# Three more input tiles transposed by DMA, loads and transposes on one queue, and a three-operation refining step

**Profile.** The page is one execution under the profiler, slowest core; times in us unless marked ns, Lnnn a source line. Parts: engine busy times, 40 slices in busy tenths (PEclk is TensorE's granted clock), DMA queues, the critical chain, the costliest instruction groups (busy, mean ns, idle before and its releaser), DMA issues.

```text
span 593.2 us, 7817 instructions; the slowest of 8 cores (592.5 to 593.2 us)
## 1 busy us (share of the span) xinstructions
PE 583.0 (98%) x3012; PEld 283.2 (48%) x3012; DVE 163.3 (28%) x272; ACT 138.7 (23%) x239; POOL 70.3 (12%) x111
## 2 busy tenths in 40 slices
PE   6899999999999999999999999999999999999998
PEld 5754474544444444444444444444444444444444
DVE  5678044443003021211212030303121221203033
ACT  2565550100330302122120303030212112130300
POOL 8034000796200000000000000000000000000000
PEclk9999999999999999999999999999999999999999
DMA  8995768740592002804500072090000000212034
GB/s 174 253 319 108 93 122 101 117 69 0 73 174 38 0 2 27 101 15 53 90 1 0 1 97 46 2 141 1 2 0 1 0 1 1 90 54 106 36 124 161
DMA packets 26420, 41.42 MB, mean 70 GB/s; under 512 B 9616, under 2 KB 9872, under 8 KB 26384
## 3 DMA queue, kind: packets, MB, share of 16 engines
q0 software_dynamic: 12752, 29.36, 29.1%
q1 hardware_dynamic: 13632, 11.56, 6.6%
HBM read 51.40 MB, written 8.39 MB: 101 GB/s over the span
## 4 chain that ended last, share of the span: by engine, by line
PE 96%; DMA 3%; POOL 1%; issue 0%; DVE 0%; DVEq 0%; POOLq 0%
PE pb L350 37%; PE pb L331 37%; PE pb L312 9%; PE pb L274 9%; DMA win_sb<-wint 3%; PE pb L294 2%; PE pb L258 0%; POOL acc L174 0%; POOL win_sb L177 0%; DVE acc L476 0%; POOL i L183 0%; DVEq L475 0%; POOLq L77 0%
## 5 line engine op out<-in xcount | busy, mean ns | idle before, releaser
L350 PE MATMUL pb<-w2p,hid 128*128 128x512 bf16 (+1 forms) x1032 | 223.5, 377 | 0.0
L331 PE MATMUL pb<-xn,w1p 128*128 128x512 bf16 x1024 | 223.5, 379 | 0.0
L476 DVE TENSOR_TENSOR acc<-pb,acc 128x512 f32<-128x512 f32 x129 | 88.6, 687 | 353.1 <-PE pb L350 353.1
L564 ACT ACTIVATE hid<-pb,small_sb 128x512 bf16<-128x512 f32 x128 | 88.0, 687 | 368.6 <-PE pb L331 368.6
L350 PEld LDWEIGHTS pb<-w2p,hid 128*128 128x128 bf16 x1032 | 101.1, 98 | 120.1
L331 PEld LDWEIGHTS pb<-xn,w1p 128*128 128x128 bf16 x1024 | 100.0, 98 | 121.0
L274 PE MATMUL pb<-win_sb,xn 128*128 128x512 bf16 (+1 forms) x336 | 60.8, 338 | 1.9 <-ACT xn L492 0.9
L312 PE MATMUL pb<-wout_sb,att 128*128 128x512 bf16 x256 | 55.6, 379 | 0.0
L274 PEld LDWEIGHTS pb<-win_sb,xn 128*128 128x128 bf16 x336 | 32.2, 98 | 27.4 <-issue 2.7
L312 PEld LDWEIGHTS pb<-wout_sb,att 128*128 128x128 bf16 x256 | 25.0, 98 | 29.8
L241 POOL TENSOR_TENSOR acc<-acc,b_sb 128x1024 f32<-128x1024 f32 x16 | 37.2, 2348 | 6.1 <-DVE acc L445 6.1
(11 more groups left out here) (40 smaller groups left out, 88.7 us busy)
## 6 DMA issues: line engine op xcount, KB each, us to landing
w1p<-w POOLq DMA_DIRECT2D x4, 2048.0 KB, 25.7
w2p<-w POOLq DMA_DIRECT2D x4, 2048.0 KB, 19.5
out<-acc SPq DMA_DIRECT2D x31, 256.0 KB, 2.0
acc<-xp POOLq DMA_DIRECT2D x15, 512.0 KB, 24.4
win_sb<-wint POOLq DMA_DIRECT2D x4, 512.0 KB, 15.4
wout_sb<-woutt POOLq DMA_DIRECT2D x1, 2048.0 KB, 17.2
acc<-xp SPq DMA_DIRECT2D x1, 512.0 KB, 4.1
xh<-xp POOLq DMA_DIRECT2D x1, 512.0 KB, 31.9
```

The costliest lines, as they stand in the source:

```text
L331: mm = pe.matmul(pb[4 + g1 % 4][:, :], w1p[p % 2][:, col:col + 128], xn[:, dc * TOK + c * 512:dc * TOK + (c + 1) * 512], start=(dc == 0), ...
L350: mm = pe.matmul(pb[g2 % 4][:, 0:n], hid[i % 2][:, b * 512 + tt * 128:b * 512 + (tt + 1) * 128], w2p[p % 2][:, b * 1024 + col:b * 1024 + c ...
L476: v.tensor_tensor(dst, pb[g2 % 4][:, 0:n], dst, op=ALU.add).then_inc(s_fin, 1)
L564: sc.activation(hid[i % 2][:, b * 512:(b + 1) * 512], pb[4 + g1 % 4][:, :], AF.Relu, bias=small_sb[:, blk:blk + 1]).then_inc(s_relu, 1)
```

**Starting point.**

| | us |
|---|---|
| median of 3 runs | 595.67 (595.39 to 596.65) |
| profiled execution | 594.79 |
| its span on the slowest core | 593.2 (all cores 592.5 to 593.2) |
| TensorE matmuls busy | 583.0 (98%) |
| VectorE busy | 163.3 (28%) |
| ScalarE busy | 138.7 (23%) |
| GpSimd busy | 70.3 (12%) |
| chain that ended last | TensorE 96%, DMA 3%, GpSimd 1% |

**Computes.**

```python
xn = layernorm(x)                                  # over the last axis, eps 1e-5
v  = (xn @ input_weights.T) in 8 heads of 128
attended[h, q] = sum_k gauss_h(k - q) * v[h, k]    # fixed Gaussian weights, no softmax
x  = x + attended @ output_weight.T + relu(xn @ w1 + b1) @ w2 + b2    # w1: 1024 x 4096
```

**Patch.** The TensorE transposes of tiles 6, 7 and 8, with the copies behind them, give way to DMA transposes on SP's queue. The loads of tiles 10 to 16 and of the small table move from GpSimd's place, or from ahead, to SP's queue between the transposes, and SP no longer waits for the last load before the first transpose. The refining step is written with -0.5 folded into the first operation and `(q + 1.5) * r` as the last: three operations on GpSimd for five, and on VectorE the variance is handed to ScalarE one operation earlier. The places on ScalarE where the first estimate of tiles 9, 13 and 16 is made (the list `ROOT_BEHIND`) move by one eviction.

```diff
--- before.py
+++ after.py
@@ -46,7 +46,10 @@
           (0, 512, 256), (1, 512, 256), (2, 512, 256), (3, 0, 256), (3, 256, 256), (3, 512, 256),
           (0, 768, 256), (1, 768, 256), (2, 768, 256), (3, 768, 256)]
 
-XT = 9
+
+XT = 6
+LX = 10
+LOADS_BEHIND = {6: (10,), 7: (11, 12), 8: (13, 14), 9: (15,), 10: (16,)}
 
 NP = 5
 NSLOT = 6
@@ -65,7 +68,7 @@
 
 
 
-ROOT_BEHIND = {16: 7, 17: 8, 19: 9, 20: 10, 21: 11, 22: 12, 23: 13, 25: 14, 26: 15, 27: 16}
+ROOT_BEHIND = {16: 7, 17: 8, 18: 9, 20: 10, 21: 11, 22: 12, 24: 13, 25: 14, 26: 15, 28: 16}
 
 
 def groups_of(t):
@@ -149,14 +152,15 @@
         @block.sync
         def _(sync):
             sync.dma_start(xin(0)[:, :], xp[0:128, :]).then_inc(s_x[0], 16)
-            sync.wait_ge(s_x[6], 16)
-            sync.dma_start(small_sb[:, :], small[:, :]).then_inc(s_small, 16)
-            sync.wait_ge(s_x[NT - 1], 16)
             for t in range(XT, NT):
                 sync.wait_ge(s_xn, t + 1)
                 sync.dma_start_transpose(
                     xn.rearrange("p (c n) -> p c n", c=8)[:, :, t * 128:(t + 1) * 128],
                     xntm[t % NSLOT][:, :]).then_inc(s_xd[t - XT], 16)
+                for u in LOADS_BEHIND.get(t, ()):
+                    sync.dma_start(xin(u)[:, :], xp[u * 128:(u + 1) * 128, :]).then_inc(s_x[u], 16)
+                if t == 10:
+                    sync.dma_start(small_sb[:, :], small[:, :]).then_inc(s_small, 16)
             sync.wait_ge(s_wout, 16)
             sync.dma_start(b2_sb[:, :], b2t[:, :]).then_inc(s_b2, 16)
 
@@ -188,7 +192,7 @@
             load_win(2)
             load_x(4)
             load_win(3)
-            for t in range(5, NT):
+            for t in range(5, LX):
                 load_x(t)
 
             g.iota(g0[:, :], pattern=[[-1, GW]], base=REACH[3], channel_multiplier=1,
@@ -197,18 +201,15 @@
             def root(t):
 
                 r, q, ve1 = rs[:, t:t + 1], nw[:, t:t + 1], ve[:, t:t + 1]
+
+                done = 2 * (t - NP)
                 g.wait_ge(s_r0, t + 1)
-
-                done = 4 * (t - NP)
-                g.tensor_scalar(ve1, mv[:, 2 * t + 1:2 * t + 2], float(np.float32(EPS)), None,
-                                op0=ALU.add).then_inc(s_step, 1)
-                g.tensor_tensor(q, r, r, op=ALU.mult).then_inc(s_step, 1)
+                g.tensor_scalar(ve1, mv[:, 2 * t + 1:2 * t + 2], float(np.float32(EPS)), -0.5,
+                                op0=ALU.add, op1=ALU.mult).then_inc(s_step, 1)
+                g.wait_ge(s_step, done + 1)
+                g.tensor_scalar(q, ve1, r, r, op0=ALU.mult, op1=ALU.mult).then_inc(s_step, 1)
                 g.wait_ge(s_step, done + 2)
-                g.tensor_tensor(q, q, ve1, op=ALU.mult).then_inc(s_step, 1)
-                g.wait_ge(s_step, done + 3)
-                g.tensor_scalar(q, q, -0.5, 1.5, op0=ALU.mult, op1=ALU.add).then_inc(s_step, 1)
-                g.wait_ge(s_step, done + 4)
-                g.tensor_tensor(r, r, q, op=ALU.mult).then_inc(s_root, 1)
+                g.tensor_scalar(r, q, 1.5, r, op0=ALU.add, op1=ALU.mult).then_inc(s_root, 1)
 
             for t in range(NP, NT):
                 root(t)
@@ -404,25 +405,22 @@
                 v.bn_stats(st6[t % 2][:, 0:6], xin(t)[:, 0:512])
                 v.bn_stats(st6[t % 2][:, 6:12], xin(t)[:, 512:1024])
                 v.drain()
-                if t >= NP:
-                    v.bn_aggr(mv[:, 2 * t:2 * t + 2], st6[t % 2][:, :]).then_inc(s_var, 1)
-                    return
-                v.bn_aggr(mv[:, 2 * t:2 * t + 2], st6[t % 2][:, :])
-                v.drain()
-                v.tensor_scalar(ve[:, t:t + 1], mv[:, 2 * t + 1:2 * t + 2], float(np.float32(EPS)),
-                                None, op0=ALU.add).then_inc(s_var, 1)
+                v.bn_aggr(mv[:, 2 * t:2 * t + 2], st6[t % 2][:, :]).then_inc(s_var, 1)
 
             def normalise(t):
                 r, q = rs[:, t:t + 1], nw[:, t:t + 1]
                 if t >= NP:
                     v.wait_ge(s_root, t - NP + 1)
                 else:
+
+                    v.drain()
+                    v.tensor_scalar(ve[:, t:t + 1], mv[:, 2 * t + 1:2 * t + 2], float(np.float32(EPS)), -0.5,
+                                    op0=ALU.add, op1=ALU.mult)
+                    v.drain()
                     v.wait_ge(s_r0, t + 1)
-                    v.scalar_tensor_tensor(q, r, ve[:, t:t + 1], r, op0=ALU.mult, op1=ALU.mult)
+                    v.tensor_scalar(q, ve[:, t:t + 1], r, r, op0=ALU.mult, op1=ALU.mult)
                     v.drain()
-                    v.tensor_scalar(q, q, -0.5, 1.5, op0=ALU.mult, op1=ALU.add)
-                    v.drain()
-                    v.tensor_mul(r, r, q)
+                    v.tensor_scalar(r, q, 1.5, r, op0=ALU.add, op1=ALU.mult)
                     v.drain()
                 if NSLOT <= t < XT + NSLOT:
                     v.wait_ge(s_xt, t - NSLOT + 1)
@@ -480,10 +478,7 @@
             def rstd(t):
                 r = rs[:, t:t + 1]
                 sc.wait_ge(s_var, t + 1)
-                if t >= NP:
-                    sc.activation(r, mv[:, 2 * t + 1:2 * t + 2], AF.Ln, bias=eps_sb[:, 0:1])
-                else:
-                    sc.activation(r, ve[:, t:t + 1], AF.Ln)
+                sc.activation(r, mv[:, 2 * t + 1:2 * t + 2], AF.Ln, bias=eps_sb[:, 0:1])
                 sc.drain()
                 sc.activation(r, r, AF.Exp, scale=-0.5).then_inc(s_r0, 1)
```

**Estimate beforehand.** TensorE was taken to bound the kernel where the change acts; three spared transposes, 1.35 us, with little or no wait and nothing counted for the rest, took 595.67 us to 594.4 us, a gain of 0.21%, range 593.8 to 597.2 us.

**Effect.** Change in run time: +0.58%.

The changed kernel takes 598.92 us (median of 6 runs, 598.59 to 600.57) against 595.70 us: 1.0058 times the time of before, 95% interval 1.0042 to 1.0073. That is 3.2 us slower, where 1.3 us faster was forecast. A few executions fall in a slower state of the chip (one of before, at 624.11 us, and two of one experiment, near 653 us); the ratios and their intervals leave these out.

What follows compares the result with a forecast made beforehand.

Steps and rivals of the forecast that it cites:

- TensorE bounds the stage: From the matmuls at 22.82 us TensorE runs without a gap, so work spared behind that point shortens the end.
- three of its transposes, 0.45 us each: Transposes of tiles 6, 7 and 8 taken off TensorE: 0.45 us each, 1.35 us spared in all.
- the shorter refining step: On engines that TensorE doesn't wait for at this place; nothing counted for it.
- The step that failed: SP's queue until tile 9: four transposes and five loads, 13.1 us from 35.5 us, plus 1.8 us latency; landing at 50.5 us.
- the loads behind a transpose: On SP's queue, each load of 512 KB takes 1.54 us of all DMA engines at 340 GB/s.
- 3.62 us per tile: Behind tile 6, whose values begin at 39.9 us, TensorE needs a tile every 3.62 us.
- the margin of 0.2 us: Tile 9's transpose lands at 50.5 us and is needed at 50.7 us, so it just fits.
- The named danger: Without overlap on SP's queue, 3.2 us per transpose: tile 9 lands at 56.0 us, TensorE waits 5.3 us, kernel 599.6 us.
- all slower outcomes: Whole kernel slower by over 0.2%: chance 0.25.
- The strongest rival: Experiments' theory: with loads on GpSimd's queue, tile 8's transpose lands within 4.5 us, kernel about 594.3 us; no chance given.

**Why the prediction was wrong.**

**The main cause.** The loads that the change puts between the DMA transposes on one queue keep the transposes from landing in time. Tile 8's transpose landed 8.4 us after its issue on the slowest core, where a transpose without loads around it takes 3.0 us. TensorE, which bounds the kernel, came to that tile at about 46.0 us, and began it at 49.16 us. On all eight cores TensorE waited for late tiles, 1.2 to 3.2 us in all. The cause was shown by taking those loads out from between the transposes and issuing them later, with tiles 10 to 16 computed from the data of earlier tiles and all else as after the change: tile 8's transpose landed 3.0 to 3.1 us after its issue, every transpose within 5.5 us, TensorE waited for none, and the time fell from 1.0058 to 0.9992 times that of before (594.73 us). One load fewer ahead of tile 8 gave 596.75 us.

**What was right.** TensorE bounds the stage, and three of its transposes, 0.45 us each, were saved: 1.35 us. With the loads out of the way the median core gained 1.2 us, though only about 0.5 us of it reached the slowest core. Nothing was counted for the shorter refining step, and alone it measured 1.0001 times the time of before.

**The step that failed.** The prediction added up the busy time of the DMA engines, 1.36 us for a transpose and 1.54 us for a load, as if the queue ran them back to back, put one latency of 1.8 us at the end, and so found tile 9 just in time and tile 8 with 1 us to spare, landing at 46.0 us. It landed at 48.9 us on the slowest core. From the issue of tile 6's transpose to the landing of tile 8's the sum gives 10.5 us; the eight cores took 11.7 to 14.0 us.

On the slowest core the queue left the engines idle between transfers: from 42 to 43 us they were busy 6% of the time, between the end of tile 7's transpose and the start of load 11, which had been issued 3 us earlier. There was another such hole from 38.75 to 39.5 us, when load 10 had sent a first few packets and stopped. The landings part from the sum at just these places: load 10 landed 2.4 us behind tile 6's transpose (41.4 against 39.0 us) and load 11 landed 3.4 us behind tile 7's (45.8 against 42.4 us), each counted at 1.54 us. That makes 2.7 of the 2.9 us by which tile 8 was late. So the terms that failed are the loads behind a transpose, sized by busy time alone. Not every change has a hole, and its place varies: on core 3 it came later, from 46 to 47 us, inside tile 8's transpose. What the queue does in the holes no run shows.

**A smaller error.** The pace of TensorE was read off a merged row as 3.62 us per tile. Such a row includes the tail of its last matmul. From start to start it is 3.45 us, so by the prediction's own count tile 9 was needed 0.5 us earlier than it said, and the margin of 0.2 us was none from the outset.

**The sum on the slowest core**, from TensorE's timeline of the same core in both kernels. Up to the values of tile 4 the two agree within 0.02 us. The attention began at 78.42 us before and at 81.92 us after, 3.50 us later: 1.35 us saved, 3.17 us without work ahead of tile 8 (46.0 to 49.16), 1.43 us for the values behind it (32.76 us, while another core with the same wait but its full clock took 31.33), and 0.25 us that stay unexplained. Behind that another 1.2 us are lost: 0.2 us in a wait for VectorE, and 0.9 us in a stretch of lower clock (0.91 from 120 to 130 us), which all four cores of that die showed at once and no run here explains.

**The clock.** No term of the prediction allowed for it. Where TensorE had idled some 3 us ahead of tile 8, the granted clock then fell to 0.50 on three cores for about 3 us, and on a fourth with an idle time of 2.78 us it stayed at 1.00. So it followed the wait, on most cores but not all, and behind it the values took 1.43 us longer on the slowest core. With 44 matmuls put into that gap the clock fell in few cases, yet the kernel took 599.31 us, no less: in that run tile 9's transpose landed later than after the change on most cores, and TensorE waited for it, and on two cores the matmuls themselves came in the way. What the lower clock costs the kernel by itself stays open.

**The named danger.** The prediction did name what happened, transposes and loads that do not overlap on their queue, at 599.6 us, close to the 598.92 us measured. That the two agree so well is luck: it had TensorE wait 5.3 us for tile 9, where on the slowest core it waited 3.2 us for tile 8 and for no later tile, and the rest was lost to the lower clock and to small terms. It gave all slower outcomes a chance of 0.25, because the sum of busy times fitted. A fit with 0.2 us of margin in the middle of eleven deadlines, each with its own delays on eight cores, should have made it the likely case: the slowest core ends the kernel, and TensorE, which runs without a gap behind that stage, has no slack to make up a wait.

**The strongest rival** was that only the order on the one queue holds the transposes back. It fell: with the loads on GpSimd's queue at about the same times a transpose took 17.7 us to land and the kernel 609.13 us, and with all loads at the front, as in the kernel before, 604.47 us. There the transposes got two packets of 250 bytes for each of 3.5 KB of the loads, and moved at a fifth of their rate without loads. The kernel before avoided this by waiting for the last load ahead of its first DMA transpose.

**What to carry to other kernels.**

A DMA transpose that lands in 3 us on a quiet queue is to be budgeted by what is in flight around it: on the same queue, everything ahead of it and idle stretches of 0.5 to 1 us between transfers, as seen here, and beside another queue's loads, the time until those loads are done. If work is taken off the engine that bounds a kernel and given to DMAs, compare the landing time of each tile with the time at which the engine needs it, core by core, and ask for a margin of several us before the saving is counted. A stage without slack turns one late transfer into lost time that does not come back.

**What the runs showed of the hardware.**

- Transposes alone on the engines, 48 to 50 us of the kernel with all loads at the front, moved 0.42 MB in 2 us, 210 GB/s with the last 0.25 us all but idle; from 48 to 49 us alone it was 264 GB/s. The Trainium skill, page "Advanced Engine Details and Errata", section "X-Bar Transpose (TRN2)", calls such transposes as fast as regular DMAs, at an expected 350 to 400 GB/s. For these of 128 x 1024 bf16 within SBUF the measurement says otherwise: the loads here ran at 340 GB/s.
- SP itself is held up while transfers ahead are in flight: the issue of a transpose took 1.2 us with a quiet queue, and 2.56 us for tile 8 and 3.71 us for tile 9 behind loads after the change.
- Beside seven memsets on GpSimd of 128 x 1024 float32 one after the other, a VectorE operation that otherwise takes 0.81 us took 8.86 us.
